# Attention by row tiles with the sums by matmul, and a sequence-major norm before it

### What is the reference?

```python
h = _layernorm(x, axis=-1) * (1 + cb) + sb            # cb, sb: one row for each of the 32 positions
ln1 = _ln(h, ln1_weight, ln1_bias)
qkv = (ln1 @ qkv_weight.T).reshape(S, B, N_KV, (Q_PER_KV + 2) * HEAD_DIM)
...
scores = jnp.einsum('sbhd,tbhd->bhst', q, k) / jnp.sqrt(jnp.float32(HEAD_DIM))
attn = jax.nn.softmax(jnp.where(causal[None, None], scores, NEG), axis=-1)
attn_out = jnp.einsum('bhst,tbhd->sbhd', attn, v).reshape(S, B, H)
hidden_after_attn = hidden_states + attn_out @ proj_weight.T
```

### Which lines change?

The norm takes its chunks in sequence-major order straight from `bufX` (no gather). The first normalisation moves from ScalarE to VectorE, the modulation becomes two ScalarE activations with scale and bias, the reciprocal root is Exp(-0.5 Ln(var + eps)) on ScalarE, GpSimd writes `bufA` and ScalarE writes `bufH` batch-major, with a stride. In the attention, the scores of a block are 32 matmuls on row tiles of 32 rows, with q drained once and unpadded; v comes from 64 matmuls on column tiles; the whole subtraction is GpSimd's; the sums are four matmuls of the unnormalised Exp with a constant of ones, into the bank that q uses; ScalarE makes the reciprocals as Exp(-Ln(sum)); and VectorE multiplies by them after the product with v. `sc` has three buffers, `vd` four. Both stages load one table set that holds Exp and Ln. All loops over chunks and blocks are unrolled. In the diff below the removed lines are left out, since they stand in the functions above.

```diff
+        "sumh": (p[:, None] // S == np.arange(4 * HD)[None, :] // HD) * 1.0,
...
+            ha = E.bufA[:].rearrange("p (b s) -> p s b", s=S)
+            nc.gpsimd.memset(blank[:], 0.0).then_inc(zeroed, 1)
+            pool.wait_ge(zeroed, 1)
+            nc.gpsimd.tensor_copy(blank[:, :, :, D], E.const("empty").rearrange("p (n r) -> p n r", r=8)).then_inc(blanked, 1)
+            for c in range(NCH):
+                pool.wait_ge(hb_ready, c + 1)
+                nc.gpsimd.tensor_copy(ha[:, 2 * c:2 * c + 2, :],
+                                      hb[c % 2][:].rearrange("p (s b) -> p s b", b=B)).then_inc(h_kept, 1)
...
+            def turn(src, dst, done):
                 for j in range(4):
+                    i = nc.tensor.transpose(dst[:, j * P:(j + 1) * P], src[:, j * P:(j + 1) * P], E.ident)
+                i.then_inc(done, 1)
+            def turn_x(c):
+                wait(pe, normed_A, c - 1)
+                turn(E.bufX[:, c * CH:(c + 1) * CH], ppA[c % 2], turned_A)
+            turn_x(0)
+            for n in range(NCH + 4):
+                if 0 <= (c := n - 4) < NCH:
+                    pe.wait_ge(normed_B, c + 1)
+                    wait(pe, l1_ready, c - 1)
+                    turn(xm[c % 2], ppD[c % 2], back_B)
+                if 0 <= (c := n - 2) < NCH:
+                    pe.wait_ge(hb_ready, c + 1)
+                    wait(pe, normed_B, c - 1)
+                    turn(hb[c % 2], ppC[c % 2], turned_B)
+                if 0 <= (c := n - 1) < NCH:
+                    pe.wait_ge(normed_A, c + 1)
+                    wait(pe, hb_ready, c - 1)
+                    turn(xn[c % 2], ppB[c % 2], back_A)
+                if n + 1 < NCH:
+                    turn_x(n + 1)
         @block.vector
         def _(dve):
+            def statistics(c, turned, pp, stats, stats_made, mv, mv_ready):
+                dve.wait_ge(turned, c + 1)
                 for j in range(4):
+                    i = nc.vector.bn_stats(stats[c % 2][:, j, :], pp[c % 2][:, j * P:(j + 1) * P])
+                i.then_inc(stats_made, 1)
+                dve.wait_ge(stats_made, c + 1)
                 for j in range(4):
+                    i = nc.vector.bn_aggr(mv[c % 2][:, j, :], stats[c % 2][:, j, :])
+                i.then_inc(mv_ready, 1)
+            for n in range(NCH + 3):
+                if n < NCH:
+                    statistics(n, turned_A, ppA, statsA, stats_A, mvA, mv_A)
+                if 0 <= (c := n - 3) < NCH:
+                    dve.wait_ge(rstd_B, c + 1)
+                    nc.vector.scalar_tensor_tensor(shiftB[c % 2][:], mvB[c % 2][:, :, 0], -1.0, rstdB[c % 2][:],
+                                                   ALU.mult, ALU.mult).then_inc(shift_B, 1)
+                if 0 <= (c := n - 1) < NCH:
+                    dve.wait_ge(rstd_A, c + 1)
+                    wait(dve, back_A, c - 1)
+                    for j in range(4):
+                        i = nc.vector.tensor_scalar(xn[c % 2][:, j * P:(j + 1) * P], ppA[c % 2][:, j * P:(j + 1) * P],
+                                                    mvA[c % 2][:, j, 0:1], rstdA[c % 2][:, j:j + 1], ALU.subtract, ALU.mult)
+                    i.then_inc(normed_A, 1)
+                if 0 <= (c := n - 2) < NCH:
+                    statistics(c, turned_B, ppC, statsB, stats_B, mvB, mv_B)
         @block.scalar
         def _(act):
+            def root(c, mv, mv_ready, ln_made, rstd, rstd_ready):
+                act.wait_ge(mv_ready, c + 1)
+                nc.scalar.activation(rstd[c % 2][:], mv[c % 2][:, :, 1], ACT.Ln, bias=E.eps).then_inc(ln_made, 1)
+                act.wait_ge(ln_made, c + 1)
+                nc.scalar.activation(rstd[c % 2][:], rstd[c % 2][:], ACT.Exp, scale=-0.5).then_inc(rstd_ready, 1)
+            nc.scalar.preload_act_table_set("natural_log_exp_and_others")
+            l1 = E.bufH[:].rearrange("p (b s) -> p s b", s=S)
+            for n in range(NCH + 5):
+                if 0 <= (c := n - 4) < NCH:
+                    act.wait_ge(back_B, c + 1)
+                    nc.scalar.activation(l1[:, 2 * c:2 * c + 2, :], ppD[c % 2][:].rearrange("p (s b) -> p s b", b=B),
+                                         ACT.Identity, bias=E.col("ln1b"), scale=E.col("ln1w")).then_inc(l1_ready, 1)
+                if 0 <= (c := n - 3) < NCH:
+                    act.wait_ge(shift_B, c + 1)
+                    wait(act, back_B, c - 1)
+                    for j in range(4):
+                        i = nc.scalar.activation(xm[c % 2][:, j * P:(j + 1) * P], ppC[c % 2][:, j * P:(j + 1) * P],
+                                                 ACT.Identity, bias=shiftB[c % 2][:, j:j + 1], scale=rstdB[c % 2][:, j:j + 1])
+                    i.then_inc(normed_B, 1)
+                if n < NCH:
+                    if n > 1:
+                        act.wait_ge(normed_A, n - 1)
+                    root(n, mvA, mv_A, ln_A, rstdA, rstd_A)
+                if 0 <= (c := n - 1) < NCH:
+                    act.wait_ge(back_A, c + 1)
+                    wait(act, turned_B, c - 1)
+                    wait(act, h_kept, c - 1)
+                    for k in range(2):
+                        at = 2 * c + k
+                        i = nc.scalar.activation(hb[c % 2][:, k * B:(k + 1) * B], ppB[c % 2][:, k * B:(k + 1) * B],
+                                                 ACT.Identity, bias=E.mod[:, 3, at:at + 1], scale=E.mod[:, 4, at:at + 1])
+                    i.then_inc(hb_ready, 1)
+                if 0 <= (c := n - 2) < NCH:
+                    wait(act, shift_B, c - 1)
+                    root(c, mvB, mv_B, ln_B, rstdB, rstd_B)
...
+        q = ring(2, "q", [P, 2, HB, S])
+        kd = ring(2, "kd", [P, HB, 4, S])
+        vd = ring(4, "vd", [P, NB, 2, 4 * HD])
+        sc = ring(3, "sc", [P, W])
+        mx = ring(2, "mx", [P, W // S])
+        pT = ring(2, "pT", [P, 4, HB, 2 * S])
+        lns = ring(2, "lns", [P, BT])
+        rs = ring(2, "rs", [P, BT])
+        ot = ring(2, "ot", [P, HB, 2, S])
         identb = sb(st, "identb", [P, P], BF16)
         maskb = sb(st, "maskb", [P, S], BF16)
+        wpz = sb(st, "wpz", [P, 2, 2, D])
+        psL = ps(st, "psL", [P, 4, HB, 2 * S])
+        psQS = ps(st, "psQS", [P, BT])
         psKV = ps(st, "psKV", [P, 512])
+        psO = ps(st, "psO", [P, BT])
         psP = ps(st, "psP", [P, BT])
...
+            def project_in(c):
+                l1 = E.bufH[:, c * BT:(c + 1) * BT]
+                wait(pe, k_ready, c)
+                wait(pe, v_ready, c)
+                for bh in range(2):
+                    nc.tensor.matmul(psK[64 * bh:64 * bh + 64], E.wk[:], l1[:, bh * 256:(bh + 1) * 256],
+                                     start=True, stop=True, tile_position=(0, 64 * bh))
+                for b in range(NB):
+                    for j in range(4):
+                        i = nc.tensor.matmul(psV[32 * j:32 * j + 32, b], l1[:, b * S:(b + 1) * S], wv4[:, j],
+                                             start=True, stop=True, tile_position=(0, 32 * j))
+                i.then_inc(kv_made, 1)
+                wait(pe, ln_ready, c - 3)
+                wait(pe, q_ready, c)
+                for g in range(2):
+                    for bh in range(2):
+                        i = nc.tensor.matmul(psQS[64 * bh:64 * bh + 64, g * 256:(g + 1) * 256], E.wq[:, g * 64:(g + 1) * 64],
+                                             l1[:, bh * 256:(bh + 1) * 256], start=True, stop=True, tile_position=(0, 64 * bh))
+                i.then_inc(q_made, 1)
+            def score(c):
+                pe.wait_ge(q_ready, c + 1)
+                pe.wait_ge(k_ready, c + 1)
+                wait(pe, turned, c)
+                for r in range(4):
+                    nc.tensor.matmul(psL[:, r].rearrange("p b x -> p (b x)"), identb[:],
+                                     maskb[:].unsqueeze(1).to_broadcast([P, 16, S]), start=True, stop=False)
+                for b in range(HB):
+                    for r in range(4):
+                        row = slice(32 * r, 32 * r + 32)
+                        i = nc.tensor.matmul(psL[:, r, b], kd[c % 2][row, b].rearrange("p j s -> p (j s)"),
+                                             q[c % 2][row, :, b], start=False, stop=(b == HB - 1), tile_position=(32 * r, 0))
+                i.then_inc(scored, 1)
+            def average(c):
+                pe.wait_ge(pT_ready, c + 1)
+                pe.wait_ge(v_ready, c + 1)
+                wait(pe, ot_ready, c)
+                for b in range(HB):
+                    for r in range(4):
+                        bh, jg = divmod(r, 2)
+                        i = nc.tensor.matmul(psO[32 * r:32 * r + 32, b * 64:(b + 1) * 64], vd[c % 4][:, bh * HB + b, jg, :],
+                                             pT[c % 2][:, r, b, :], start=True, stop=True, tile_position=(0, 32 * r))
+                i.then_inc(av_made, 1)
+                wait(pe, q_ready, min(c + 4, NBLK))
+                for r in range(4):
```

(198 more changed lines are left out.)

93 lines of the change are left out of this document (removed).

### Where does the old version spend its time?

How to read it: one execution, slowest core, us unless ns; L and a number is a source line. 1 busy time by engine, 2 the same in 40 slices (tenths; PEclk the granted TensorE clock), 3 DMA queues, 4 the chain that set the end, 5 groups by cost and what they waited for, 6 DMA issues and landing times. The chain is left out here.

```text
span 1658.3 us, 17027 instructions
## 1 busy us (share of the span) xinstructions
PE 1240.3 (75%) x5376; PEld 712.5 (43%) x5376; DVE 1137.8 (69%) x1821; ACT 916.6 (55%) x1477; POOL 839.9 (51%) x670
## 2 busy tenths in 40 slices
PE   5698989898989898856567766555410899999953
PEld 2233434343434343325344444354310677777642
DVE  5789898889898989959579888677520343343323
ACT  3896969596969695427767787543210333322310
POOL 6545445353536151035334444307776488788881
PEclk8899999999999999976579899755555899999985
DMA  6000000000000000038000000001111555555437
GB/s 236 1 0 0 1 0 0 1 0 0 1 0 0 0 0 1 0 136 291 0 1 2 0 0 0 1 1 53 54 53 50 108 81 85 90 78 79 58 34 209
DMA packets 80429, 70.69 MB, mean 43 GB/s; under 512 B 7760, under 2 KB 70640, under 8 KB 79984
## 3 DMA queue, kind: packets, MB, share of 16 engines
q1 hardware_dynamic: 50928, 46.61, 8.9%
q0 software_dynamic: 27136, 19.15, 8.5%
q10 hardware_dynamic: 2304, 4.20, 0.7%
HBM read 28.97 MB, written 40.96 MB: 42 GB/s over the span
## 5 line engine op out<-in xcount | busy, mean ns | idle before, releaser
L722 DVE TENSOR_TENSOR_SCAN g<-a,w 128x1024 f32<-128x1024 f32 x256 | 563.4, 2265 | 50.6 <-PE yp L344 43.1
L344 PE MATMUL yp<-g,diag_cb 128*128 128x512 f32 x1024 | 495.9, 631 | 65.4 <-DVE yg L673 37.1
L344 PEld LDWEIGHTS yp<-g,diag_cb 128*128 128x128 f32 x1024 | 198.2, 200 | 352.2 <-issue 243.3
L472 ACT ACTIVATE a<-dt,A 128x1024 f32<-128x1024 f32 x256 | 287.6, 1144 | 109.3 <-DVE g L722 106.3
L1500 POOL DMA_INDIRECT sums<-eyo,etoken x160 | 249.2, 1558 | 46.1 <-issue 42.4
L1447 ACT ACTIVATE ehid<-e_pH 128x512 f32<-128x512 f32 x160 | 95.6, 597 | 210.2 <-PE e_pH L1429 210.2
L1463 DVE TENSOR_SCALAR eyo<-e_pY,eweight 128x128 f32<-128x128 f32 x160 | 45.0, 344 | 186.1 <-DMA sums<-eyo,etoken 132.1
L1312 POOL DMA_INDIRECT slots<-orows,oidx x128 | 123.1, 962 | 90.8 <-DVE oidx L1273 52.1
L1436 PEld LDWEIGHTS e_pY<-w,ehid 128*128 128x128 f32 x1280 | 149.1, 192 | 19.2 <-issue 18.7
L1429 PE MATMUL e_pH<-exT,w 128*128 128x512 f32 x320 | 146.1, 599 | 5.8 <-DVE exT L1455 5.7
L1436 PE MATMUL e_pY<-w,ehid 128*128 128x128 f32 x1280 | 149.5, 275 | 0.4 <-DVE eyo L1463 0.4
(11 more groups left out here) (205 smaller groups left out, 1985.3 us busy)
## 6 DMA issues: line engine op xcount, KB each, us to landing
slots<-blank SPq DMA_DIRECT2D x20, 528.0 KB, 6.2
exr<-slots SPq DMA_DIRECT2D x40, 264.0 KB, 3.0
sums<-blank SPq DMA_DIRECT2D x13, 512.0 KB, 6.4
w<-in_w SPq DMA_DIRECT2D x16, 256.0 KB, 3.6
bufH<-sums SPq DMA_DIRECT2D x8, 512.0 KB, 7.2
out<-cfo ACTq DMA_DIRECT2D x16, 256.0 KB, 4.2
bufH<-in_x SPq DMA_DIRECT2D x1, 3072.0 KB, 15.8
bufX<-in_xT SPq DMA_DIRECT2D x1, 3072.0 KB, 22.7
```

The source lines that it names most:

```text
L344: i = nc.tensor.matmul(yp[:, q * CH:(q + 1) * CH], E.diag_cb[:, h, n, :], g_[j % G_RING][:, q * CH:(q + 1) * CH], start=(n == 0), stop=(n ...
L472: nc.scalar.activation(a[j_ring(g, j)][:], dt[g % 2][:, h, :], ACT.Exp, scale=E.A[:, h, n:n + 1]).then_inc(decay_ready, 1)
L722: nc.vector.tensor_tensor_scan(g_[j % G_RING][:], a[j_ring(g, j)][:], w[:, h, :], 0.0, ALU.mult, ALU.add).then_inc(scanned, 1)
```

### How long did it take before?

| quantity | value |
|---|---|
| time, median of 3 runs (lowest to highest) | 1659.24 us (1658.37 to 1663.49) |
| profiled execution, its time and span | 1660.09 us, 1658.3 us |
| busy over the span: PE, DVE, ACT, POOL | 75%, 69%, 55%, 51% |
| mean granted TensorE clock | 0.848 |
| first and last transposition of scores | 835.3 us, 1051.6 us |
| norm, DVE: shift (L848), scaling (L861), copies (L867), spare (L837), reciprocals (L846) | 13.5, 11.0, 8.4, 4.9, 5.1 us |
| norm, ACT: two normalisations (L876), output (L893), roots (L883, L890) | 48.2, 12.9, 10.0 us |
| attention, DVE, one block: row sums, half subtraction, reciprocal, copy | 2.28, 1.23, 0.55, 1.5 us |
| attention, GpSimd, one block: half subtraction, multiplication | 2.95, 3.64 us |
| scaling of 128x128 from PSUM by DVE in the next stage (L1284), 36 of them | 12.3 us |

### Faster or slower?

Faster: a run takes 3.8% less time than it did.

The changed kernel takes 1596.87 us (1596.08 to 1599.96) against 1659.53 us, a ratio of 0.9622 with a 95% interval from 0.9606 to 0.9638: 62.7 us less.

| stretch | before | after | gained |
|---|---|---|---|
| up to the first transposition of scores | 835.3 us | 818.5 us | 16.8 |
| from the first to the last of 16 | 216.3 us | 172.4 us | 43.9 |
| from there to the next stage's first activation | 24.5 us | 20.9 us | 3.6 |
| the rest | 582.2 us | 584.0 us | -1.8 |

What follows compares the result with a forecast made beforehand. The prediction took a ring of 12.8 us a block to bound the attention and ScalarE, at 5.0 to 5.3 us a chunk, the norm. 1659 - 26 (attention) - 8 (norm) = 1625 us, 1588 to 1660 in eight cases of ten.

Steps and rivals of the forecast that it cites:

- the attention's gain: In the attention: a block falls from 14.42 to 12.8 us, 16 x 1.6 = 26 us gained.
- VectorE paced the block before: In the attention before the change: VectorE busy 16.55 of 20 us; its about 13 us a block become 8 to 9.
- The new round through the drained q: In an attention block: scores, next projection, ScalarE's drains, sums in q's PSUM bank, output projection; about 13.3 us, taken as 12.8.
- mask and scores: In an attention block: 1.05 us of mask and 2.5 for 32 row tiles, 4.24 before.
- K and V: TensorE's projections in an attention block: 2.9 us, V being 64 tiles.
- sums: TensorE's row sums in an attention block: 1.6 us.
- The output projection: TensorE's output step in an attention block: 1.3 us.
- ScalarE's three drains with hand-overs: In an attention block: kd 1.57, V 1.5, q 0.65 and hand-overs 0.3 us.
- the round alone holds the block: In the attention: no engine fills the period after the change; what remains is a ring, taken as 12.8 us.
- The norm: In the norm: ScalarE takes over the pace from VectorE at about 5.0 to 5.3 us a chunk, 8 us gained.
- The way to slower: In the attention: TensorE idles each ring, its clock falls from 0.91 towards 0.67, ring 16.5, about 1685 us; slower 0.12.

### Why was the prediction right, and where its terms were off?

The main cause: before, ScalarE set the period of an attention block, and the change cut its drains. ScalarE ran Exp, the output drain, 16 drains of V (3.62 us), a wait of 2.9 us for projections that waited for those drains, 8 drains of q (3.08 us) and K, 14.52 us in a closed round against a period of 14.42. With V in 4 drains (1.52 us) and q in one (0.60 us), and the output multiplied by VectorE, the period is 11.49 us; 15 periods gave 43.9 of 62.5 us. Shortening V's drains alone in the kernel before brought the period to 13.64 us and the time to 1647.91 us against 1657.01; taking 2.83 us a block of work from VectorE instead brought nothing. Cutting the new kernel's drains of V and q into 16 and 8 pieces again, with the instructions of VectorE, GpSimd and TensorE left alone, gave a period of 16.41 us and 1677.36 us, slower than before. Of these 4.9 us a block, the drains themselves are 2.65; some 2.5 are matmuls that took nearly twice as long, at a granted clock of 0.78 over the blocks.

How the gain divides among the change's edits was not tried. With V's drains alone short, a round through mask and scores held the block at 13.64 us, so the rest must come from other edits; by that round the row-tiled scores (4.24 us became 1.94) and the single drain of q come first.

Forecast: 1625 us, 1588 to 1660. Measured: 1596.87 us, faster as forecast and inside the range, but 28 us below the point and 9 us from the range's lower end.

- **That the attention's gain would be the larger part** held: 44 us in the blocks against 26 forecast. With the new attention behind the old norm the kernel took 1609.59 us, 47 us less than its neighbouring runs of the kernel before. The sum had the way into the attention and its tail at nothing; they gave 4.6 and 3.6 us.
- **That VectorE paced the block before** was suggested by listing its busy share and the 5 us it would lose first. It was wrong: with 2.83 us of row sums and reciprocals taken out of the kernel before, the time was 1656.35 us against 1657.01. A share of 83% in a window was compatible with slack; the closed round of ScalarE, which waited only for projections that waited for its own drain of V, was what to read. The slip did not reach the sum, which went from the measured 14.42 us straight to the new round.
- **The new round through the drained q** (scores, projection, drains, sums in q's bank, output projection) was named rightly and shows in the trace, but four of its terms were too large, so that the sum came to 13.3 us, taken as 12.8, and one block measured 11.57: mask and scores 3.55 forecast, 2.90 measured; K and V 2.9, measured 2.08; sums 1.6, measured 0.99. The output projection went the other way, 1.3 forecast and 1.84 measured, as it became four matmuls. ScalarE's three drains with hand-overs, 4.0 forecast, took 3.76. Most of the missing 28 us is this sizing: 43.9 us gained in the blocks less the 26 forecast, about 18.
- **That the round alone holds the block** was only half right. With the output projection moved into TensorE's wait for q, the wait of 15.1 us in 13 blocks shrank to 0.8 in one, a wait of 11.0 us in 11 blocks for VectorE's addition came up, the period fell only to 11.32 us, and the kernel was slower, 1604.85 us, by a longer tail (29.5 us for 20.9). Only with the addition moved as well did the period fall to 10.71 us, and 1592.12 us.
- **The norm** was forecast at 8 us with ScalarE as its new pace. ScalarE is the fullest engine there, 19.25 us of 20, but a chunk takes 4.14 us and not 5.0 to 5.3: ScalarE is busy 4.0 us of it where 4.6 were forecast, its activations overlap (four of 452 ns on average in 1.47 us), and it waits for only 3.2 of the 65 us from 735 us on. The norm's chunks became 10.1 us shorter, 62.8 us for 72.9 from the first statistics to the last; the times with and without the new norm put it at 13 to 15. That ScalarE paces it now is read from the trace and was not tried; VectorE, 18.73 of 20 us, is close behind.
- **The way to slower**, a TensorE that waits in every round and loses its clock, did not come: the wait in a round was only 1.6 us, TensorE was busier (16.29 of 20 us for 13.85), and the granted clock rose from 0.91 to 1.00 in the window from 960 us. The mechanism is real, however. With the drains in pieces TensorE waited up to 4.3 us in a round, the granted clock over the blocks was 0.78, between levels of 1.2 and 2.4 GHz, and the two steps behind the wait took 5.6 us instead of 3.1.

The Trainium skill, page "TensorEngine Tiling (Array Packing)", section "Performance Considerations", warns that tiling speeds up TensorE but not the way out of PSUM, and that the copies may become the limit. The trace here agrees in direction: 32 row-tiled score matmuls take 1.94 us, and the three drains behind the projections 3.58 us of a round of 11.57.

### What carries over to other kernels?

Work and waits of any engine add up to the period, so the sum alone shows nothing. Ask of each wait whether what it waits for could start only when this engine's own work had ended: then the round is closed and a candidate for the pace, whatever another engine's busy share says, and taking work off the other engine tests it. Look at a drain's instructions and layout before its bytes: for the same elements 16 drains of 32x64 took 3.62 us, 16 that stay on their partitions 2.17 and 4 of 32x256 1.52, so that of the 2.1 us saved 0.65 are the number and the rest the layout. And before a wait is closed, look for the next round of nearly its length, here a single bank that VectorE frees late.

### What was not expected of the hardware?

- GpSimd's half of the subtraction, the same 128x1024 operation on the same kind of tiles, took 2.95 us before and 1.91 us after. Before, VectorE did its own half of it, with both inputs in SBUF, for 1.22 us from the same moment on; after, its operations beside it read at most one tile of SBUF. In the kernel before, GpSimd's multiplication of 128x2048, beside such VectorE work, took 3.64 us, 1.82 for each 1024. VectorE's copy of 128x512 took 0.52 us where no subtraction ran on GpSimd (at 823.00 us); the 14 copies that began during one took 1.23 to 2.13 us, and each ended 0.27 or 0.28 us behind the subtraction's end.

```profile
L1003 POOL TENSOR_TENSOR sc<-sc,mx x15: 2947/2949/2953, 840.0 to 1041.9; 128x1024 f32<-128x1024 f32 x15
...
L1074 DVE COPY lb<-bufH x16: 517/1532/2134, 817.7 to 1027.7; 128x512 f32 x10, 128x512 f32<-128x512 f32 x6
```

```profile
L1020 POOL TENSOR_TENSOR sc<-sc,mx x30: 1909/1912/1917, 822.2 to 985.2; 128x1024 f32<-128x1024 f32 x30
```

  The first fence is the readers of the tiles in the kernel before, the second those after; the durations are min/median/max in ns. The Trainium skill, page "SBUF — State Buffer", section "Who interferes with whom", says that a VectorE instruction with two SBUF inputs contends with a GpSimd instruction that reads SBUF. The 1.04 us more fit that; no run here isolates it.
- 16 drains of V of 32x64 took 3.62 us before and 2.17 us when cut anew in the changed kernel; 8 of q took 3.08 and 2.60. Those of before moved rows to other partitions and wrote with larger strides; which of it costs the difference stays open.
